# Writing the negative maxima into the score banks with copies ahead of the score matmuls

### What is the reference?

```python
# n = 1, s = 2048, width 128; 16 heads of width 64 in 4 groups: 4 query heads share one K and one V
Q = (X @ Wq).reshape(n, s, NUM_GROUPS, HEADS_PER_GROUP, KEY_WIDTH)
K = (X @ Wk).reshape(n, s, NUM_GROUPS, KEY_WIDTH)
V = (X @ Wv).reshape(n, s, NUM_GROUPS, VALUE_WIDTH)
raw = jnp.einsum('bsgwe,btge->bstgw', Q, K * scale)
attn = jax.nn.softmax(raw, axis=2)
A = jnp.einsum('bstgw,btge->bsgwe', attn, V).reshape(n, s, NUM_HEADS * VALUE_WIDTH)
return X + A @ Wpost
```

### What was edited?

The matmuls of `sel` by `row` are gone. Instead the negative maxima of both heads, spread over all 128 partitions, are copied into the two banks of a step before its scores (`fill`): by ScalarE for ten key steps of a block, by VectorE for six (the odd ones but 7 and 9). The score matmuls then accumulate on what lies there. To have the row on every partition, `turn` becomes `spread`, which turns a broadcast column of each head, so four transposes and one `keep_row` more for each block; the waits move along, `look` runs 24 steps ahead instead of 22, and the key chunks of the next group move from the middle of a block to its end.

```diff
-LEAD = 22
+LEAD = 24
+def by_vector(n):
+    return n >= 3 and n % 2 == 1 and n % KEYS not in (7, 9)
+def fills_by(n):
+    return sum(by_vector(i) == by_vector(n) for i in range(n + 1))
...
-        nm = m.sb("nm", [P, 2, 4, P])
-        row = m.sb("row", [P, 2, BANK], F32R)
-        sel = m.sb("sel", [P, P], F32R)
+        nm = m.sb("nm", [P, 2, 4, 2])
+        row = m.sb("row", [P, 2, 2, BANK])
...
             def score(n):
                 j, kt = divmod(n, KEYS)
-                wait(pe, k.exped, n - 1)
                 if kt == 0:
                     pe.wait_ge(k.qT_kept, j + 1)
                     pe.wait_ge(k.kT_kept, 4 * (group(j) + 1))
-                    pe.wait_ge(k.row_kept, j + 1)
+                    pe.wait_ge(k.row_kept, 2 * j + 2)
...
+                pe.wait_ge(k.filled_dve if by_vector(n) else k.filled_act, fills_by(n))
                 for h in range(2):
-                    pe.matmul(psS[:, 2 * (n % 2) + h, :], kT[half[h], group(j) % 2, kt * P:(kt + 1) * P],
-                              qT[half[h], j % 3, :], start=True, stop=False)
-                for h in range(2):
-                    last = pe.matmul(psS[:, 2 * (n % 2) + h, :], sel[half[h], :], row[half[h], j % 2, :],
-                                     start=False, stop=True)
+                    last = pe.matmul(psS[:, 2 * (n % 2) + h, :], kT[half[h], group(j) % 2, kt * P:(kt + 1) * P],
+                                     qT[half[h], j % 3, :], start=False, stop=True, skip_group_check=True)
                 last.then_inc(k.scored, 1)
...
-            def turn(j):
+            def spread(j, h):
...
                 for i in range(4):
-                    last = pe.transpose(psW[:, i * P:(i + 1) * P], nm[:, j % 2, i, :], g.ident[:])
+                    last = pe.transpose(psW[:, i * P:(i + 1) * P], nm[:, j % 2, i, h:h + 1].broadcast_to([P, P]), g.ident[:])
                 last.then_inc(k.turned, 1)
...
-                if dl == 5 and chunk_of(j):
+                if dl in (5, 6) and exists(j + 1):
+                    spread(j + 1, dl - 5)
+                if dl == 7 and chunk_of(j):
...
-                if dl == 6 and exists(j + 1):
-                    turn(j + 1)
...
+            def fill(n):    # VectorE
+                j = n // KEYS
+                dve.wait_ge(k.row_kept, 2 * j + 2)
+                dve.wait_ge(k.exped, n - 1)
+                dve.tensor_copy(psS[:, 2 * (n % 2):2 * (n % 2) + 2, :], row[:, j % 2]).then_inc(k.filled_dve, 1)
...
                     if 0 <= n + i < STEPS:
                         top(n + i)
+                if 3 <= 2 * d + 3 < STEPS and by_vector(2 * d + 3):
+                    fill(2 * d + 3)
...
+            def fill(n):    # ScalarE
+                j = n // KEYS
+                act.wait_ge(k.row_kept, 2 * j + 2)
...
+                wait(act, k.exped, n - 1)
+                act.copy(psS[:, 2 * (n % 2):2 * (n % 2) + 2, :], row[:, j % 2]).then_inc(k.filled_act, 1)
...
-                if dl == 7 and exists(j + 1):
-                    keep_row(j + 1)
-                if 0 <= 2 * d < STEPS:
-                    exp(2 * d)
-                    exp(2 * d + 1)
+                if dl in (6, 7) and exists(j + 1):
+                    keep_row(j + 1, dl - 6)
+                for n in (2 * d, 2 * d + 1):
+                    if 0 <= n < STEPS:
+                        exp(n)
+                for n in (2 * d + 2, 2 * d + 3):
+                    if 0 <= n < STEPS and not by_vector(n):
+                        fill(n)
```

More of the change, by code:

```diff
@@ L1381, in __init__ @@
         self.zeroed = sem("zeroed")
-        self.sel_made = sem("sel_made")
         self.k_done = sem("k_done")
@@ L1396, in __init__ @@
         self.scored = sem("scored")
+        self.filled_act = sem("filled_act")
+        self.filled_dve = sem("filled_dve")
         self.exped = sem("exped")
@@ L1481, in b_heads_phase @@
         scale = 1.0 / math.sqrt(B_HD)
-        times = range(-11, STEPS // 2 + 6)
+        times = range(-LEAD // 2, STEPS // 2 + 6)
         NC = S // BANK
@@ L1496, in _ @@
         def _(pool):
-            pool.memset(nm[:], 0.0).then_inc(k.zeroed, 1)
-            pool.memset(sel[:].bitcast(F32), 0.0).then_inc(k.sel_made, 1)
             pool.memset(ones[:], 1.0).then_inc(k.zeroed, 1)
[L1500 to L1504, removed]
             for n in range(STEPS):
@@ L1529, in values @@
                 pe.matmul(psS[:, i % 4, (t % 2) * 2 * P:(t % 2 + 1) * 2 * P], yT[:, t * P:(t + 1) * P], wv[:],
-                          start=True, stop=True).then_inc(k.v_done, 1)
+                          start=t % 2 == 0, stop=True, skip_group_check=True).then_inc(k.v_done, 1)
             def queries(j):
                 wait(pe, k.qr_kept, min(j, 1))
-                wait(pe, k.row_kept, j - 1)
+                wait(pe, k.row_kept, 2 * (j - 1))
+                if chunk_of(j - 3):
+                    gr, c = chunk_of(j - 3)
+                    pe.wait_ge(k.kr_kept, 4 * gr + c + 1)
                 pe.matmul(psW[:], wq[:, j // NC], yT[:, tokens(j)], start=True, stop=True).then_inc(k.q_done, 1)
@@ L1583, in total @@
                 pe.wait_ge(k.qr_kept, min(j + 4, BLOCKS))
-                pe.wait_ge(k.row_kept, min(j + 2, BLOCKS))
+                pe.wait_ge(k.row_kept, 2 * min(j + 2, BLOCKS))
                 wait(pe, k.added, j)
@@ L1596, in project @@
                 last.then_inc(k.projected, 1)
-            def turn(j):
[L1600 to L1605, removed]
+            def spread(j, h):
+                if h == 0:
+                    pe.wait_ge(k.negated, j + 1)
+                    pe.wait_ge(k.qr_kept, min(j + 2, BLOCKS))
+                    wait(pe, k.added, j - 1)
+                else:
+                    pe.wait_ge(k.row_kept, 2 * j + 1)
                 for i in range(4):
-                    last = pe.transpose(psW[:, i * P:(i + 1) * P], nm[:, j % 2, i, :], g.ident[:])
+                    last = pe.transpose(psW[:, i * P:(i + 1) * P], nm[:, j % 2, i, h:h + 1].broadcast_to([P, P]), g.ident[:])
                 last.then_inc(k.turned, 1)
@@ L1612, in _ @@
             queries(0)
-            pe.wait_ge(k.zeroed, 2)
-            pe.wait_ge(k.sel_made, 3)
+            pe.wait_ge(k.zeroed, 1)
             for d in times:
@@ L1619, in _ @@
                     look(n + LEAD)
-                if -11 <= d < -3:
-                    values(2 * d + 22)
+                if -12 <= d < -4:
+                    values(2 * d + 24)
                 if 0 <= n < STEPS:
@@ L1626, in _ @@
                     look(n + LEAD + 1)
-                if -11 <= d < -3:
-                    values(2 * d + 23)
+                if -12 <= d < -4:
+                    values(2 * d + 25)
                 if 0 <= n - 2 < STEPS:
@@ L1637, in _ @@
                     project(j - 1)
-                if dl == 5 and chunk_of(j):
+                if dl in (5, 6) and exists(j + 1):
+                    spread(j + 1, dl - 5)
+                if dl == 7 and chunk_of(j):
                     gr, c = chunk_of(j)
-                    wait(pe, k.added, j)
+                    pe.wait_ge(k.row_kept, 2 * j + 4)
                     keys_of(gr, c, psW[:])
-                if dl == 6 and exists(j + 1):
-                    turn(j + 1)
         @block.vector
@@ L1658, in negate @@
                 dve.wait_ge(k.topped, (j + 1) * KEYS)
-                dve.wait_ge(k.zeroed, 1)
-                wait(dve, k.turned, j - 1)
-                dve.tensor_reduce(nm[:, j % 2, :, 0:P:B_HD], mx[:, j % 2], axis=AX.X, op=ALU.max, negate=True)\
+                wait(dve, k.turned, 2 * (j - 1))
+                dve.tensor_reduce(nm[:, j % 2], mx[:, j % 2], axis=AX.X, op=ALU.max, negate=True)\
                    .then_inc(k.negated, 1)
@@ L1687, in _ @@
                     add(j - 1)
-                if dl == 5 and exists(j + 1):
+                if dl == 4 and exists(j + 1):
                     negate(j + 1)
@@ L1717, in values, with keep_row @@
                    .then_inc(k.v_kept, 1)
[L1719 to L1722, removed]
+            def keep_row(j, h):
+                act.wait_ge(k.turned, 2 * j + h + 1)
+                wait(act, k.filled_act, fills_by(KEYS * (j - 1) - 2) if j > 1 else 0)
+                wait(act, k.filled_dve, fills_by(KEYS * (j - 1) - 1) if j > 1 else 0)
+                act.copy(row[:, j % 2, h, :], psW[:]).then_inc(k.row_kept, 1)
+            def fill(n):
+                j = n // KEYS
+                act.wait_ge(k.row_kept, 2 * j + 2)
+                if n < 2:
+                    act.wait_ge(k.v_kept, NT // 2)
+                wait(act, k.exped, n - 1)
+                act.copy(psS[:, 2 * (n % 2):2 * (n % 2) + 2, :], row[:, j % 2]).then_inc(k.filled_act, 1)
             def keep_out(j):
@@ L1740, in _ @@
                 j, dl = divmod(d, 8)
+                if dl == 0 and chunk_of(j - 1):
+                    gr, c = chunk_of(j - 1)
+                    keys_of(gr, c, psW[:])
                 if dl == 1 and exists(j - 1):
@@ L1744, in _ @@
```

(14 more changed lines are left out.)

### What does the profiler show before the change?

The page is one execution under the profiler, slowest core; times in us unless marked ns, Lnnn a source line. Parts: engine busy times, 40 slices in busy tenths (PEclk is TensorE's granted clock), DMA queues, the critical chain, the costliest instruction groups (busy, mean ns, idle before and its releaser), DMA issues. The chain is left out here.

```text
span 2755.1 us, 49686 instructions
## 1 busy us (share of the span) xinstructions
PE 2372.6 (86%) x19160; PEld 1309.7 (48%) x19160; DVE 1715.3 (62%) x2425; ACT 1391.0 (50%) x3120; POOL 1486.4 (54%) x870
## 2 busy tenths in 40 slices
PE   3676478876976999999999999999999957887697
PEld 2454236744863444444444444444444423774486
DVE  6655795587565555556555655556556359558755
ACT  3553257754952444444444444444444435775595
POOL 3000260154021888888888888888888956015402
PEclk9786699998985999999999999999999989899898
DMA  2100002100200000000000000000000000210021
GB/s 75 41 4 2 26 0 52 27 13 20 45 27 9 1 1 1 1 1 1 1 1 1 1 1 1 1 1 1 1 1 1 1 26 1 52 27 13 20 44 30
DMA packets 37696, 39.16 MB, mean 14 GB/s; under 512 B 14724, under 2 KB 26136, under 8 KB 37464
## 3 DMA queue, kind: packets, MB, share of 16 engines
q1 hardware_dynamic: 37464, 35.98, 5.3%
HBM read 15.52 MB, written 1.05 MB: 6 GB/s over the span
## 5 line engine op out<-in xcount | busy, mean ns | idle before, releaser
L1516 POOL TENSOR_TENSOR bh_acc<-bh_acc,bh_pt 128x1024 f32<-128x1024 f32 x448 | 1057.4, 2360 | 164.3 <-ACT bh_pt L1734 115.1
L1654 DVE TENSOR_REDUCE bh_mx<-bh_psM 128x2 f32<-128x1024 f32 x512 | 625.7, 1222 | 466.4 <-PE bh_psM L1546 466.4
L1734 ACT ACTIVATE bh_pt<-bh_psS 128x1024 f32<-128x1024 f32 x512 | 524.2, 1024 | 596.1 <-PE bh_psS L1564 577.6
L1561 PE MATMUL bh_psS<-bh_qT,bh_kT 64*128 64x512 f32 x2048 | 525.4, 591 | 0.0
L1576 PE MATMUL bh_psO<-bh_pt,bh_v 128*64 128x512 f32 x2048 | 495.7, 605 | 0.0
L1564 PE MATMUL bh_psS<-bh_row,bh_sel 64*128 64x512 f32 x1024 | 408.1, 792 | 0.0
L1546 PE MATMUL bh_psM<-bh_kr,bh_qr 64*128 64x512 f32 x1024 | 236.2, 456 | 14.9 <-DVE bh_mx L1654 13.3
L1576 PEld LDWEIGHTS bh_psO<-bh_pt,bh_v 128*64 128x64 f32 x2048 | 124.3, 136 | 241.5 <-issue 152.7
L1561 PEld LDWEIGHTS bh_psS<-bh_qT,bh_kT 64*128 64x128 f32 x2048 | 193.8, 186 | 88.8 <-issue 62.4
L1546 PEld LDWEIGHTS bh_psM<-bh_kr,bh_qr 64*128 64x128 f32 x1024 | 99.8, 189 | 244.5 <-issue 240.0
L1667 DVE RECIPROCAL bh_psW<-bh_psW 128x128 f32<-128x128 f32 x128 | 121.6, 954 | 87.0 <-PE bh_psW L1587 87.0
(11 more groups left out here) (467 smaller groups left out, 4477.3 us busy)
## 6 DMA issues: line engine op xcount, KB each, us to landing
f_wqkv<-in_wqkv SPq DMA_DIRECT2D x6, 768.0 KB, 4.1
f00b_vs<-f_V SPq DMA_DIRECT2D x32, 128.0 KB, 2.4
f01b_vs<-f_V SPq DMA_DIRECT2D x32, 128.0 KB, 2.3
f10b_vs<-f_V SPq DMA_DIRECT2D x32, 128.0 KB, 2.4
f11b_vs<-f_V SPq DMA_DIRECT2D x32, 128.0 KB, 2.4
g_tab<-in_tables SPq DMA_DIRECT2D x1, 2048.0 KB, 9.2
f_w<-in_w SPq DMA_DIRECT2D x4, 341.0 KB
a_v<-a_v SPq DMA_DIRECT2D x8, 144.0 KB, 2.8
```

The source lines that it names most:

```text
L1516: pool.tensor_tensor(acc[:, j % 2], acc[:, j % 2], pt[:, n % RING], ALU.add).then_inc(k.summed, 1)
L1561: pe.matmul(psS[:, 2 * (n % 2) + h, :], kT[half[h], group(j) % 2, kt * P:(kt + 1) * P], qT[half[h], j % 3, :], start=True, stop=False)
L1654: dve.tensor_reduce(mx[:, j % 2, q, :, c], psM[:], axis=AX.X, op=ALU.max).then_inc(k.topped, 1)
L1734: act.activation(pt[:, n % RING], psS[:, 2 * (n % 2):2 * (n % 2) + 2, :], ACT.Exp).then_inc(k.exped, 1)
```

### How long did it take before?

| | us |
|---|---|
| time, median of 3 | 2757.38 |
| the profiled execution, its own time | 2756.85 |
| its span in the trace | 2755.1 |
| PE busy | 2372.6 (86%) |
| DVE busy | 1715.3 (62%) |
| ACT busy | 1391.0 (50%) |
| POOL busy | 1486.4 (54%) |

### What was predicted before the run?

TensorE was taken to bound the stage before the change, and three nearly equal loops (TensorE, GpSimd, ScalarE) after it. A block 2.3 us shorter, 32 times, gave 2757 - 73 + 2 = 2686 us, range 2645 to 2745 us.

### Faster or slower?

Change in run time: -2.7%.

| | before | after |
|---|---|---|
| time, median | 2756.8 us (4 runs) | 2680.4 us (4 runs, 2679.8 to 2685.1) |
| ratio to before, 95% interval | | 0.9727 (0.9711 to 0.9744) |
| span of the profiled execution | 2755.1 us | 2678.3 us |
| one block of stage B, mean | 41.57 us | 38.88 us |
| busy VectorE / ScalarE | 1715.3 / 1391.0 us | 1927.2 / 1678.4 us |

The account below looks back on a forecast made before the run.

Parts of the forecast that it names:

- A removed pair of matmuls: In each step on TensorE: removing two matmuls saves 0.2 to 0.34 us, 3.2 to 5.4 us of a block.
- A second turning: On TensorE in each block of stage B: the added turning costs 0.6 us.
- A loop through ScalarE: In every pair: two exponentials, a fill and a score take 4.1 us, some 4.4 with handoffs; TensorE needs 4.0 to 4.3.
- The longer lead: At the start of the stage: `look` running further ahead costs about 2 us.
- The sum: Whole kernel: a block of 39.3 us, 2.3 us less, 32 times, plus the start: 2757 - 73 + 2 = 2686 us.
- three loops that would disturb one another: In a block: nearly equal loops of TensorE, GpSimd (floor 35.4 us) and ScalarE disturb one another, giving 39.3 us.
- The way to the other side: ScalarE's copies do not overlap, VectorE's fills come late: pair 4.8 us, block 42.2 us, kernel about 2776 us; slower, chance 0.12.

### Why was the prediction right, and which step of it was not?

The cause of the 76 us is that two matmuls per key step left the list of TensorE, which had no gap in the middle of stage B. With those matmuls left out of the kernel before, and nothing put in their place, the time fell by 93.5 us; with VectorE's reductions moved forward as well it fell by 110 us, and a block by 3.73 us, 119 us in 32 blocks. The change keeps 76 us of that; a second turning in each block (19 us), reductions that come late (some 13 us) and a longer start and end of the stage (8 us) take most of the rest.

- *A removed pair of matmuls was priced at 0.2 to 0.34 us.* It is worth 0.23 us: a pair of key steps went from 4.71 to 4.25 us. The lower end was right. The reason given was that they ran directly behind other matmuls to the same banks, while the cheap score that served as the nearest row starts a new group; no run tests it.
- *A second turning costs 0.6 us of a block.* In the trace it takes 0.58 us. Doing all transposes of both turnings twice made the kernel 23 us slower, 0.42 us of a block for four of them. TensorE has no room for added work, but four transposes are cheaper behind their like than as a group of their own.
- *A loop through ScalarE (two exponentials, a fill, a score), GpSimd's sums and TensorE disturb one another, and this costs part of the gain.* This step failed. The loop was put at 4.4 us for a pair, above TensorE's. But with every fill left out the kernel took 2679.4 us, and with all sixteen fills of a block on ScalarE 2682.0 us, against 2680.4, and a block 38.86 and 38.88 us against 38.88: the fills lie beside TensorE's work. A plain pair takes 4.25 us with the fills and without them. The output, query and row copies did not come on top either: with ScalarE 85% busy the block stayed as long. GpSimd did not stop the gain: the kernel before without the maxima's matmuls and with the reductions first got down to 37.84 us a block. Its lag is seen at the end of the stage, where TensorE waits 7.3 us for the last sums in place of 4.05 us.
- *What stands in its place* is a wait that the prediction did not name. In each pair of key steps TensorE computes two groups of cheap scores into the same tile, and the second must wait until VectorE has reduced the first to maxima. VectorE has one list; at four places of a block a reciprocal stood ahead of a reduction, at one an addition, and the first of the four and the addition made their reduction late. Before the change the maxima's matmuls stood between the two cheap scores and hid it: the gap from the start of the first to that of the second was 2.51 us in all pairs, and the second started at least 0.35 us behind the end of the reduction. Now it starts 0.15 us behind it in every pair of the stage's middle, and where the reduction is late the gap is 2.30 or 2.08 us in place of 1.91. With the reductions put first the changed kernel took 2667 us, 13 us less. A ready reduction waited 0.5 us behind a reciprocal. The Trainium skill (PSUM — Partial Sum Buffer, section "Engine vs sequencer instructions") calls the queues of ScalarE, VectorE and GpSimd strict FIFO, and the trace agrees.
- *The longer lead costs 2 us at the start.* This term was too small. The first exact score starts 4.8 us later. At the start of the stage, at a granted clock of 0.50, one cheap score follows another every 2.20 us, and two more of them stand ahead of it: 4.4 us. The second turning lies in TensorE's wait for a reduction there, and without any fill the distance from the first cheap to the first exact score is the same 53.7 us (49.3 before). The remaining 0.4 us were there when the first cheap score started.
- *The sum.* The block was forecast at 39.3 us and was 38.88 us, so 0.4 us too dear, 13 us in all; the start and the end of the stage cost 8 us, not 2. The two partly cancel. The removal and the second turning alone make a block of 41.57 - 3.68 + 0.58 = 38.47 us. The forecast lay 0.8 us above that, for three loops that would disturb one another; the measured block lies 0.4 us above it, and the wait for late reductions is what was found there. That 2686 came within 6 us of 2680 is luck in this part.
- *The way to the other side, late fills and a pair of 4.8 us,* did not occur: no fill made a pair longer. The pair with the late reduction, 4.60 us, is as long without any fill.

What stays open: most of the 3 us that the reordering brought less than expected, and whether TensorE alone would need less than 4.25 us for a pair. No run made the reductions shorter or gave the cheap scores a second tile.

### What carries over to other kernels?

When one engine's list is full, price a removal by what it saves there, from start to start of whole rounds, and price work that moves to engines with slack at nothing until their list, not their sum, is shown to be too long: 558 us of copies cost 0.02 us of a block here. Then look for the waits that the removed work had been hiding, above all where a short wait of the bounding engine ends on an instruction that stands second in another engine's list. If such an instruction is ready earlier than what stands ahead of it, swap the two.

### What did the runs show of the hardware?

- A copy of 128x1024 float32 from SBUF to PSUM took 1031 ns on ScalarE and 1218 ns on VectorE; VectorE's reduction of as many elements out of PSUM took 1215 ns.
- After the change a cheap score of TensorE, its reduction by VectorE and the next cheap score take 1.92 us from start to start: the reduction starts 0.54 us behind the start of the matmuls and takes 1.23 us, and the next matmuls start 0.15 us behind its end.
- VectorE's 191 copies of this kind did not slow GpSimd's sums: 2363 ns with them, 2360 ns before, and 2362 ns with all fills on ScalarE. The Trainium skill (GPSIMD Engine Reference, section "1. Specifications") has VectorE and GpSimd contend for SBUF in a 2-port mode of VectorE or with two of its inputs in SBUF. This copy has one input, and the trace shows no contention.
- Score matmuls that accumulate on what another engine wrote to the bank are as long as those that start it: 592 ns against 591 ns on the mean, ends as the profile models them. With the fills left out, where the matmuls start the bank, a plain pair takes the same 4.25 us.
- Four transposes cost TensorE 0.58 us as a group of their own and 0.42 us behind four of their like.
